# Output rows of a Swin and mixture-of-experts kernel: scatters from GpSimd in place of block stores from SyncE

### Which function is being tuned?

```python
gate_scores = jnp.einsum('bsd,ed->bse', x, Wg) + bg
topk_scores, topk_idx = jax.lax.top_k(gate_scores, K)          # K = 2
topk_probs = jax.nn.softmax(topk_scores, axis=-1)
combine = jnp.sum(topk_probs[..., None] * jax.nn.one_hot(topk_idx, E, dtype=x.dtype), axis=-2)
out = jnp.zeros_like(x)
for e in range(E):                                             # E = 8
    h = jax.nn.relu(jnp.einsum('bsd,hd->bsh', x, W1[e]) + b1[e])
    y = jnp.einsum('bsh,dh->bsd', h, W2[e]) + b2[e]
    out = out + combine[..., e:e + 1] * y
...
h = h + _L0_ffn_ref(_layernorm(h, axis=-1), ...)               # h: (4, 3137, 64)
```

### What was edited?

SyncE's store of each block is taken out. An iota on GpSimd fills a table with the output row number of every token at the start. After the eighth addition of each full block GpSimd copies the block's four columns of row numbers to a small tile, does a small addition into a tile that nobody reads, and issues four scatters, each of 128 rows of 64 floats, to the rows that the numbers name. The two small stores of the last short block stay on SyncE and have a semaphore of their own.

```diff
+        row_of = sb("row_of", [P, G1 * NT], mybir.dt.int32)
+        turnstile = sb("turnstile", [P, 1])
+        rows_now = [sb(f"rows_now{i}", [P, NT], mybir.dt.int32) for i in range(2)]
...
-            def store(b, r, u, n):
-                sp.wait_ge(S["acc_ready"], n)
-                base = b * SEQ + 1 + r * T
-                sp.dma_start(out[bass.ds(base, T), :].rearrange("(t p) c -> p t c", p=P),
-                             acc[u][:, :, :]).then_inc(S[f"stored{u}"], 16)
-            for b in range(B):
-                with sp.Fori(0, NB // 2) as i:
-                    for u in range(2):
-                        r = i * 2 + u
-                        store(b, r, u, E * (r + b * NB + 1))
             sp.wait_ge(S["acc_ready"], E * (B * NB + 1))
             by_entry = out.rearrange("(b s) c -> s b c", b=B)
-            sp.dma_start(by_entry[1 + NB * T:SEQ], acc[0][0:TAIL, :, :]).then_inc(S["stored0"], 16)
-            sp.dma_start(by_entry[0:1], acc[0][TAIL:TW, :, :]).then_inc(S["stored0"], 16)
-            sp.wait_ge(S["stored0"], 16 * (G1 // 2 + 2))
-            sp.wait_ge(S["stored1"], 16 * (G1 // 2))
+            sp.dma_start(by_entry[1 + NB * T:SEQ], acc[0][0:TAIL, :, :]).then_inc(S["stored_tail"], 16)
+            sp.dma_start(by_entry[0:1], acc[0][TAIL:TW, :, :]).then_inc(S["stored_tail"], 16)
+            sp.wait_ge(S["stored0"], 16 * (G1 // 2 * NT))
+            sp.wait_ge(S["stored1"], 16 * (G1 // 2 * NT))
+            sp.wait_ge(S["stored_tail"], 2 * 16)
...
+            nc.gpsimd.iota(row_of[:, :], [[SEQ, B], [P, NB * NT]], 1, 1).then_inc(S["rows"], 1)
+            pool.wait_ge(S["rows"], 1)
...
                 if e == 0 and past(r, 2):
-                    pool.wait_ge(S[f"stored{u}"], r // 2 * 16)
+                    pool.wait_ge(S[f"stored{u}"], r // 2 * (16 * NT))
                 first = h2[u][0:w, 0:nt, :] if e == 0 else acc[u][0:w, 0:nt, :]
                 nc.gpsimd.tensor_tensor(acc[u][0:w, 0:nt, :], first, yc[0:w, 0:nt, :], ALU.add).then_inc(S["acc_ready"], 1)
+                if e == E - 1 and w == P:
+                    nc.gpsimd.tensor_copy(rows_now[u][:, :], row_of[:, bass.ds(r * NT, NT)]).then_inc(S["rows"], 1)
+                    pool.wait_ge(S["rows"], r + 2)
+                    pool.wait_ge(S["acc_ready"], k + 1)
+                    nc.gpsimd.tensor_tensor(turnstile[:, :], half_neg[:, 0:1], half_neg[:, 0:1], ALU.add)
+                    for t in range(NT):
+                        nc.gpsimd.indirect_dma_start(out, bass.IndirectOffsetOnAxis(rows_now[u][:, t:t + 1], 0),
+                                                     acc[u][:, t, :], None).then_inc(S[f"stored{u}"], 16)
```

More of the change, by code:

```diff
@@ L197, in swin_linattn_moe @@
                  "gdiff gmax gahead gshift gcount gsel gtotal grec comb_ready cls_in kept vb_done vb_ready gexp "
-                 "z_done h_hi h_lo e_done ye_ready yc_ready acc_ready stored0 stored1 fw_load fw_hi fw_lo").split()
+                 "z_done h_hi h_lo e_done ye_ready yc_ready acc_ready rows stored_tail stored0 stored1 fw_load fw_hi fw_lo").split()
         S = {n: sem(n) for n in names}
```

### What did one profiled run look like?

The page is one execution under the profiler, slowest core; times in us unless marked ns, Lnnn a source line. Parts: engine busy times, 40 slices in busy tenths (PEclk is TensorE's granted clock), DMA queues, the critical chain, the costliest instruction groups (busy, mean ns, idle before and its releaser), DMA issues.

```text
span 742.2 us, 40384 instructions
## 1 busy us (share of the span) xinstructions
PE 638.3 (86%) x16438; PEld 490.5 (66%) x16438; DVE 603.7 (81%) x1785; ACT 503.3 (68%) x1116; POOL 512.3 (69%) x684
## 2 busy tenths in 40 slices
PE   3699999999987757745799999999999999999995
PEld 2588878787876756634466666666666666666664
DVE  3564576868774479993799999999999999999994
ACT  3665676868773264430588788887888788877884
POOL 5444455655653146672488888888888888888887
PEclk9999976767665555555799999999999999999998
DMA  5011111111203000000000000000000000000000
GB/s 144 21 30 42 38 54 52 43 37 46 61 15 129 20 2 0 1 0 1 1 10 10 14 9 7 7 7 14 7 7 7 14 7 7 7 7 14 9 9 13
DMA packets 20698, 17.14 MB, mean 23 GB/s; under 512 B 14170, under 2 KB 18267, under 8 KB 20443
## 3 DMA queue, kind: packets, MB, share of 16 engines
q1 hardware_dynamic: 20634, 16.27, 8.1%
HBM read 9.84 MB, written 3.21 MB: 18 GB/s over the span
## 4 chain that ended last, share of the span: by engine, by line
PE 35%; POOL 24%; issue 17%; DVE 15%; ACT 6%; POOLq 1%; DMA 1%; SPq 0%; ACTq 0%; DVEq 0%
POOL yc L475 12%; PE ps L908 10%; PE ps L894 10%; POOL acc L481 9%; DVE ln_n L314 4%; PE ps L878 4%; DVE hl L840 2%; DVE smax L290 2%; PE ps L859 2%; POOL xt L324 2%; ACT hh L596 2%; ACT ye L604 1%; DVE h L712 1%; ACT xa L585 1%; PE ps L861 1%
## 5 line engine op out<-in xcount | busy, mean ns | idle before, releaser
L840 DVE SCALAR_TENSOR_TENSOR hl<-ps,hh 128x512 f16<-128x512 f32 (+1 forms) x400 | 259.3, 668 | 6.1 <-ACT hh L596 2.7
L596 ACT ACTIVATE hh<-ps 128x512 f16<-128x512 f32 (+1 forms) x400 | 232.9, 587 | 37.8 <-PE ps L1033 37.2
L1048 PEld LDWEIGHTS ps<-f_h,hh 128*128 128x128 f16 x1600 | 147.6, 98 | 76.0 <-DVE hl L840 38.6
L1048 PE MATMUL ps<-f_h,hh 128*128 128x64 f16 x1600 | 182.2, 193 | 17.6 <-DVE hl L840 17.6
L1050 PE MATMUL ps<-f_h,hl 128*128 128x64 f16 x1600 | 182.3, 193 | 0.0
L1049 PE MATMUL ps<-f_l,hh 128*128 128x64 f16 x1600 | 182.2, 193 | 0.0
L1049 PEld LDWEIGHTS ps<-f_l,hh 128*128 128x128 f16 x1600 | 144.0, 98 | 19.7
L1032 PE MATMUL ps<-xa,w_h 128*128 128x512 f16 (+1 forms) x400 | 151.3, 378 | 0.0
L1033 PE MATMUL ps<-xb,w_l 128*128 128x512 f16 (+1 forms) x400 | 150.9, 377 | 0.0
L475 POOL TENSOR_TENSOR yc<-ye,comb 128x256 f32<-128x256 f32 (+1 forms) x200 | 130.4, 652 | 29.3 <-ACT ye L604 11.5
L1050 PEld LDWEIGHTS ps<-f_h,hl 128*128 128x128 f16 x1600 | 144.3, 98 | 0.0
(11 more groups left out here) (146 smaller groups left out, 1405.9 us busy)
## 6 DMA issues: line engine op xcount, KB each, us to landing
xf<-in_x SPq DMA_DIRECT2D x24, 224.0 KB, 3.7
xv<-xs SPq DMA_DIRECT2D x28, 112.0 KB, 2.0
out_dram<-acc SPq DMA_DIRECT2D x24, 128.0 KB, 1.9
stage<-in_f SPq DMA_DIRECT2D x1, 1024.0 KB, 5.3
xf<-in_x SPq DMA_DIRECT2D x8, 112.0 KB, 2.7
stage<-in_f SPq DMA_DIRECT2D x1, 512.0 KB, 6.1
stage<-in_fb SPq DMA_DIRECT2D x1, 512.0 KB, 8.4
late_consts<-in_late SPq DMA_DIRECT2D x1, 356.0 KB
```

What stands on the lines that cost most here:

```text
L596: nc.scalar.activation(hh[e % 2][:, m, 0:n], z_src(e, m, n), ACT.Relu).then_inc(S["h_hi"], 1)
L840: nc.vector.scalar_tensor_tensor(hl[e % 2][:, m, 0:n], z_src(e, m, n), 0.0, hh[e % 2][:, m, 0:n], ALU.max, ALU.subtract).then_inc(S["h_lo" ...
L1048: nc.tensor.matmul(dst, hi, f2_h[:, f * NM + m, :], start=False, stop=False, skip_group_check=True)
```

### What were the times without the change?

| | us |
|---|---|
| median of three runs | 739.87 (737.11 to 743.51) |
| the profiled execution | 743.96 |
| its span in the profile | 742.2 |
| TensorE busy | 638.3 (86%) |
| VectorE busy | 603.7 (81%) |
| GpSimd busy | 512.3 (69%) |
| ScalarE busy | 503.3 (68%) |

### What was expected?

GpSimd was taken to bound the expert stage; 4.6 us added per block less 0.37 us slack, 4.2 us times 24, gives 102 us, so 739.9 becomes about 842 us. Predicted 845 us, range 793 to 900 us.

### Faster or slower?

The edit cost 23.0% of the run time.

| | before | after |
|---|---|---|
| median, us | 741.09 (737.11 to 743.51, 4 runs) | 911.74 (907.99 to 913.48, 4 runs) |
| span of the profiled execution, us | 742.2 | 911.1 |
| TensorE, VectorE, ScalarE, GpSimd busy, us | 638.3, 603.7, 503.3, 512.3 | 697.4, 608.1, 516.7, 608.5 |

The changed kernel takes 1.2302 times the time of before (95% interval 1.2231 to 1.2374): 170.7 us more. GpSimd is busy 96 us longer, of which 94.9 us are the scatters. One block of the expert stage, from its first addition to that of the next block, now takes 21.5 to 22.5 us in place of about 15.1 us (the last full block, which a short one follows, apart).

The account below looks back on a forecast made before the run.

Parts of the forecast that it names:

- That GpSimd paces the stage, so that work added to it lengthens the stage: Expert stage: GpSimd sets the pace at 15.17 us per block; work added beyond 0.37 us per block lengthens the stage.
- That taking the 24 stores from SyncE saves nothing: Block stores on SyncE: they landed in 1.9 us each beside the arithmetic and held up nobody, so removal saves nothing.
- A scatter at about 1.0 us of GpSimd's time, between 0.5 and 1.5 us: Each of four scatters per block on GpSimd: about 1.0 us, estimated from a 1016 ns power and a store's 1.9 us.
- Copy, addition and waits at 0.6 us: Per block on GpSimd: small copy, small addition and two waits on own results, estimated at 0.6 us together.
- The 0.37 us per block in which GpSimd waited for ScalarE, taken off as slack: Expert stage: GpSimd's waits for another engine, 8.9 us over 24 blocks, subtracted from 4.6 us added, leaving 4.2 us.
- The strongest way to the other side: Scatter descriptors made beside GpSimd's arithmetic, the rest fitting idle time and gaps: time near 741 us; within 1% chance 0.04.

### Why was the prediction wrong in size?

The main cause of the slowdown, 741.1 to 911.7 us, is that GpSimd, which already set the pace of the expert stage, has to make the scatters itself and does nothing else meanwhile. Per block this puts 5.54 us more between the last addition and the next product, 133 us over 24 blocks. The stop of 5.5 us also lets TensorE run dry and fall to half its clock: with TensorE kept busy through the stop by useless matmuls the kernel took 881.0 us, 31 us less. With the scatters replaced by plain additions of the same length, and the stores back on SyncE, the kernel still took 906.5 us; with the scatters merely taken out and the stores back on SyncE it took 747.6 us.

- That GpSimd paces the stage, so that work added to it lengthens the stage: right, though VectorE was the busier engine there before (98 of 100 us, GpSimd 88). With only the copy and the small addition left on GpSimd, 0.24 us per block, a block grew by just that, from 15.13 to 15.37 us; with the scatters it grew to about 22 us, and TensorE and VectorE wait for GpSimd.
- That taking the 24 stores from SyncE saves nothing: no run shows otherwise, and none took the stores out alone. With plain additions of the scatters' length and the stores on SyncE the expert stage, from the first block's first addition to that of the short last one, took 527.8 us; with scatters and without those stores it took 528.3 us, and before the change 363.0 us.
- A scatter at about 1.0 us of GpSimd's time, between 0.5 and 1.5 us: within these bounds, and too small by a quarter. The instruction itself is 0.99 us, but each has a further 0.33 us in front of it in which GpSimd runs nothing, so four in a row take 5.3 us (577.2 to 582.5 us in the trace), not 4.0 us. Over 24 blocks this is about 32 us. The price was taken from the engine's instruction on a 128x4 tile, and a gap ahead of a scatter was left out of it. With the four scatters spread over the next block, one of them lengthened its place by 1.0 us: behind an addition of 0.73 us the gap was 0.15 us, behind the small addition of 0.19 us it was 0.42 us, and behind another scatter, in the changed kernel, 0.30 us.
- Copy, addition and waits at 0.6 us: too large. The added interval is 5.54 us, of which the scatters with their gaps are 5.32 us; 0.2 us are left, and with the scatters taken out they cost about 5 us over the whole kernel. This made the forecast 9 us too large and happens to cancel the next step.
- The 0.37 us per block in which GpSimd waited for ScalarE, taken off as slack: wrong. By the order of the code and the trace, GpSimd waits there for a copy that follows, through TensorE, from its own low part of `xt` earlier in the same block. When the whole block moves back, this wait moves with it. It was 8.9 us before, 8.8 us with the copy and addition alone, 8.3 us with the scatters in a row and TensorE kept busy through the stop. With the scatters spread over the next block, so that one of them stands between that low part and the wait, it shrank to 1.9 us: there it was slack. This made the forecast 9 us too small.
- The step that failed, as it had no place in the sum: what a stop of 5.5 us does to the engines behind it. TensorE had no work from 581 to 585 us, its granted clock fell from 1.00 to 0.50, and the next block's first results came late: GpSimd's wait for ScalarE's copies rose from 8.9 to 52.8 us. Of the 170.7 us about 39 us are idle time of this kind, less 7 us by which GpSimd's products and additions ran shorter. These 32 us or the 32 us of the scatters' price alone would have left the sum at about 874 us; together they carry it out of the range, and only the price had bounds that covered it. With TensorE kept busy through the stop the wait was 8.3 us, the clock 1.00 and the time 881.0 us, inside the forecast range of 793 to 900 us; with the same scatters spread out it was 871.0 us. The Trainium skill, "TensorE: Matmul & The Clock Gate", section "What's actually happening", describes a clock gate that gives half the rate, 1.2 GHz, to an idle TensorE; the granted 0.50 behind the stop agrees.
- The strongest way to the other side, that the scatters' descriptors are made beside GpSimd's arithmetic at nearly no cost: it did not occur. In the timeline no instruction of GpSimd lies inside a scatter's 0.96 to 1.08 us, and the next one begins when it has ended. The Trainium skill, "DMA: Bandwidth & Descriptors", section "Anatomy of one DMA — SWDGE (gpsimd) path", calls descriptor generation a small, variable part of a transfer's fixed time and says that many descriptors can be made before their cost shows. Here a scatter of 128 rows took GpSimd 0.99 us, against 2.2 us from issue to landing; the measurement decides.
- Left out too, and small: the end of the kernel. GpSimd's closing instruction took 8.7 us in place of 0.8 us and held the end 5.1 us longer, once. With plain additions in place of the scatters it took 0.8 us.

The new sum: 133 us for the interval, about 39 us for the late copies, less 7 us for `yc` and `acc` instructions that ran a little faster, and 5 us at the end are 170 us.

Open: what GpSimd does in the 0.3 us ahead of each scatter in a row. The trace names no instruction or wait for it, and no run here separates it. Open too is what its closing instruction does for 8 us longer in a kernel with scatters.

### What carries over to other kernels?

A transfer that GpSimd issues by row numbers is work of GpSimd: cost it at about a microsecond per 128 rows plus a gap of 0.3 us each when they follow one another and, here, 5 us once at the end of the kernel, and put it there only if that engine is not the one that sets the pace. A wait inside a loop on the pacing engine is no slack for new work that stands ahead of what starts the thing waited for: here the wait kept its 8 to 9 us behind work put at the block's end, and shrank to 1.9 us when some of it stood later in the block. Count, beside the length of a stop, what it does to the engines that run dry: here 5.5 us in one piece cost about 7 us, as TensorE came back at half its clock; with the four scatters apart it cost 5.3 us.

### What did the runs show of the hardware that was not expected?

- GpSimd's closing instruction grew from 835 ns to 8688 ns with scatters issued from it, and 9838 ns where the last scatter stood at the very end; the kernel ends with it.
- The granted clock fell to 0.50 in a kernel whose TensorE had been at 1.00 for the whole stage before, behind waits of TensorE for GpSimd of 4.8 us in the mean (109.6 us in 23); 40 otherwise useless matmuls per block made the kernel 31 us faster.
- The transfers had fewer packets and landed later at once: all DMA packets went from 20698 to 11097 and the landing of 128 rows by scatter took 2.2 us, where a whole block of 512 rows from SyncE had landed in 1.9 us. In the changed kernel no wait of GpSimd for a landing shows.
- GpSimd's products of 128x256 took 627 ns in the mean with the scatters and 652 ns before; in the kernel whose TensorE kept running they took 652 ns from 450 to 850 us again. The scatters are not what makes them shorter, as with plain additions of the same length in their place it was 630 ns (450 to 720 us); what does was not tried.
